# A four-layer graph attention kernel: the first stripe starts from the row maxima of 3 of its 8 chunks

## The diff under test

Stripe 0 of layer 0 becomes a two-part stripe. Its first 24 steps use the maxima of the first 24 blocks (3 chunks); after them the sums are taken out, and the other 40 steps use the maxima of all 64 blocks. The early sums are rescaled when both are joined. The row maxima of the blocks from 24 to 134 are now issued within the 64 steps of stripe 0: 40 of them in the first 18 steps, 71 in the rest. All scores of stripe 0 are written by ScalarE, where VectorE wrote 24 of the 64. The entity table is loaded at the head of ScalarE's DMA queue, ahead of `x`, and the loads of all adjacency chunks wait for it. The product that gives `s_col` moves behind row maximum 16. The stores of chunks 2 to 7 wait until the masking of the stripe has come to the chunk before the one before them.

```diff
+SPLIT0 = 24
+LATE_FROM = 18
...
     def by_relu(k):
         L, s, u = k // KT, k % KT // TS, k % TS
+        if L == 0 and s == 0:
+            return True
...
     def two_part(S):
-        return S >= NS and S % NS == 0
+        return S % NS == 0
+
+    def split_of(S):
+        return SPLIT0 if S == 0 else SPLIT
...
-    EARLY_TURN_AT = (58, 63)
+
+    def early_turn_at(S):
+        return (26, 28) if S == 0 else (58, 63)
+
+    def late_parts_at(S):
+        return 20 if S == 0 else 48
...
+        if S == 0:
+            jobs = [(n // TS, n % TS) for n in range(SPLIT0, TS + AHEAD0)]
+            soon = TS - SPLIT0
+            at = [i * LATE_FROM // soon if i < soon else LATE_FROM + (i - soon) * (TS - LATE_FROM) // (len(jobs) - soon)
+                  for i in range(len(jobs))]
+            return [job for job, t in zip(jobs, at) if t == u]
...
-            sp.dma_start(x_aug, ent.rearrange("(b p) f -> p b f", p=P)).then_inc(ent_in, 16)
...
             for g in range(CH):
+                if 1 < g < SB:
+                    sp.wait_ge(mask_done, SB * (g - 1))
                 store(g)
...
-            load(0)
             pool.memset(ident[:, :], 0.0).then_inc(ident_step, 1)
...
-            for g in range(1, SLOTS):
+            pool.wait_ge(ent_in, 16)
+            for g in range(SLOTS):
                 load(g)
...
         def _(act):
+            act.dma_start(x_aug, ent.rearrange("(b p) f -> p b f", p=P)).then_inc(ent_in, 16)
             act.dma_start(x_cur[:, :, :], x.rearrange("(b p) f -> p b f", p=P)).then_inc(x_in, 16)
...
-            for h in range(2):
-                copy_r2(0, h)
...
-                        if two_part(S) and u == SPLIT:
+                        if two_part(S) and u == split_of(S):
                             copy_acc(S, True)
...
-            dve.wait_ge(x_in, 16)
-            then(dve.tensor_tensor(big_tmp, x_cur[:, :, :], wide_rows(0, 0, NB), ALU.mult))
-            then(dve.tensor_reduce(s_col[:, 0, :], big_tmp, AX_X, ALU.add))
...
-            for n in range(AHEAD0):
+            for n in range(SPLIT0):
                 bytes_before(n)
-                row_maximum(n // TS, n % TS)
+                row_maximum(0, n)
                 if n == SB:
                     split_sums(0)
-                if n == TS - 1:
-                    prepare(0, TS - 1)
+                if n == 2 * SB:
+                    dve.wait_ge(x_in, 16)
+                    then(dve.tensor_tensor(big_tmp, x_cur[:, :, :], wide_rows(0, 0, NB), ALU.mult))
+                    then(dve.tensor_reduce(s_col[:, 0, :], big_tmp, AX_X, ALU.add))
+            prepare(0, SPLIT0 - 1)
...
                 if by_relu(k):
+                    if k == SPLIT0:
+                        pe.wait_ge(fill_copied, fill_no[("parts", version(0))] + 1)
                     pe.wait_ge(relu_score, relus_to[k])
...
-                            if u == LATE_PARTS_AT:
+                            if u == late_parts_at(S):
                                 parts_fill(version(S))
```

More of the change, by code:

```diff
@@ L77, in two_part @@
     def two_part(S):
-        return S >= NS and S % NS == 0
+        return S % NS == 0
+    def split_of(S):
+        return SPLIT0 if S == 0 else SPLIT
     def version(S, early=False):
-        L = S // NS
-        return S if L == 0 else S + L - (1 if two_part(S) and early else 0)
+        return S + S // NS + 1 - (1 if two_part(S) and early else 0)
     def version_of(k):
-        return version(k // TS, k % TS < SPLIT)
+        return version(k // TS, k % TS < split_of(k // TS))
     TURN_AT = (1, 3)
-    EARLY_TURN_AT = (58, 63)
+    def early_turn_at(S):
+        return (26, 28) if S == 0 else (58, 63)
+    def late_parts_at(S):
+        return 20 if S == 0 else 48
     PARTS_AT = 57
@@ L92, in build @@
     S1_AT, R2_AT = (59, 60), (61, 62)
-    LATE_PARTS_AT, LATE_R2_AT = 48, (49, 51)
+    LATE_R2_AT = (49, 51)
     HSUM_FROM = 38
@@ L110, in build @@
     count_fill(("parts", 0))
-    for name in ("s1", "r2"):
-        for h in range(2):
-            count_fill((name, 0, h))
+    for h in range(2):
+        count_fill(("s1", 0, h))
     for L in range(LAYERS):
@@ L122, in build @@
                 if two_part(S):
-                    if u in LAST_TROW_AT:
+                    if L > 0 and u in LAST_TROW_AT:
                         count_fill(("trow", L, NS - 1, LAST_TROW_AT[u]))
-                    if u == HSUM_FROM + SB - 1:
+                    if L > 0 and u == HSUM_FROM + SB - 1:
                         count_fill(("hsum", L))
-                    if u == LATE_PARTS_AT:
+                    if u == late_parts_at(S):
                         count_fill(("parts", version(S)))
-                    if u in LATE_R2_AT:
+                    if L > 0 and u in LATE_R2_AT:
                         count_fill(("r2", version(S), LATE_R2_AT.index(u)))
@@ L138, in build @@
                         count_fill(("r2", version(S + 1, True), r2_at.index(u)))
-                if two_part(S) and u in EARLY_TURN_AT:
-                    count_fill(("early turn", S, EARLY_TURN_AT.index(u)))
+                if two_part(S) and u in early_turn_at(S):
+                    count_fill(("early turn", S, early_turn_at(S).index(u)))
     for h in range(2):
@@ L470, in _ @@
                             x_to_sums(L + 1, c)
-                    if two_part(S):
+                    if two_part(S) and L > 0:
                         x_to_sums(L, NS - 1)
@@ L525, in copy_acc @@
             def copy_acc(S, early=False):
-                act.wait_ge(pv_done, TS * S + SPLIT if early else TS * (S + 1))
+                act.wait_ge(pv_done, TS * S + split_of(S) if early else TS * (S + 1))
                 if S > 0:
@@ L535, in copy_acc @@
                 if S < NS:
-                    act.wait_ge(den_done, TS // 2 * (S + 1))
+                    act.wait_ge(den_done, split_of(S) // 2 if early else TS // 2 * (S + 1))
                     act.activation(den_t, banks[:, 5, :], ACT.Copy)
@@ L540, in rescale @@
             def rescale(L):
-                act.wait_ge(rescale_in, L)
+                act.wait_ge(rescale_in, L + 1)
                 act.activation(e_small[:, 7, :], pr[:, 3, :], ACT.Exp).then_inc(rescale_done, 1)
@@ L604, in _ @@
                         if S > 0 and u == 0:
-                            if two_part(S - 1):
+                            if two_part(S - 1) and S - 1 > 0:
                                 copy_turned("early turn", S - 1, 1)
                             copy_acc(S - 1)
-                        if two_part(S) and u == SPLIT:
+                        if two_part(S) and u == split_of(S):
                             copy_acc(S, True)
@@ L621, in _ @@
                         if two_part(S):
-                            if u - 1 in LAST_TROW_AT:
+                            if L > 0 and u - 1 in LAST_TROW_AT:
                                 copy_t_row(L, NS - 1, LAST_TROW_AT[u - 1])
-                            if u - 1 == LATE_PARTS_AT:
+                            if u - 1 == late_parts_at(S):
                                 copy_parts(version(S))
                                 rescale(L)
-                            if u - 1 in LATE_R2_AT:
+                            if L > 0 and u - 1 in LATE_R2_AT:
                                 copy_r2(version(S), LATE_R2_AT.index(u - 1))
@@ L636, in _ @@
                                 copy_r2(version(S + 1, True), r2_at.index(u - 1))
-                        if two_part(S) and u - 1 == EARLY_TURN_AT[0]:
-                            copy_turned("early turn", S, 0)
+                        if two_part(S) and u - 1 in early_turn_at(S):
+                            copy_turned("early turn", S, early_turn_at(S).index(u - 1))
             S = NS * LAYERS
@@ L821, in score @@
                     dve.wait_ge(exp_done, k - 2)
-                if jb < 6 or SPLIT <= jb < SPLIT + 6:
+                if jb < 6 or split_of(S) <= jb < split_of(S) + 6:
                     dve.wait_ge(fill_copied, fill_no[("r2", v, 1)] + 1)
@@ L889, in rescale_sums @@
                 dve.wait_ge(fill_copied, fill_no[("early turn", S, 1)] + 1)
-                dve.wait_ge(rescale_done, S // NS)
+                dve.wait_ge(rescale_done, S // NS + 1)
                 then(dve.tensor_tensor(acc_sb[:, :, :], acc_sb[:, :, :], wide(e_small[:, 7, :], FA), ALU.mult))
@@ L937, in _ @@
                             score(k + LEAD)
-                        if L == 0:
-                            bytes_before(k + AHEAD0)
                         for to, n in row_maxima_at(L, s, u):
+                            if to < NS:
+                                bytes_before(TS * to + n)
                             row_maximum(to, n)
-                            if n == TS - 1 or two_part(to) and n == SPLIT - 1:
+                            if n == TS - 1 or two_part(to) and n == split_of(to) - 1:
                                 prepare(to, n)
@@ L1168, in add @@
                 L, S, jb = k // KT, k // TS, k % TS
```

(27 more changed lines are left out.)

## The program it belongs to

```python
Wh = item_embs @ W;  We = entity_embs @ W
scores = (Wh @ a1)[:, None] + (We @ a2)[None, :]
e = jnp.where(scores > 0, scores, ALPHA * scores)        # leaky relu
e = jnp.where(adj > 0, e, NEG_BIG)
attention = softmax(e, axis=1)
h_prime = attention @ entity_embs + item_embs
x = layernorm(x + elu(h_prime))
```

## Baseline

| quantity | value |
|---|---|
| median of 3 runs | 3570.82 us (3567.86 to 3572.43) |
| the profiled execution | 3571.21 us, span 3569.4 us |
| busy: TensorE, VectorE, ScalarE, GpSimd | 92%, 87%, 84%, 8% of the span |
| VectorE busy from 100 to 160 us | 60.00 of 60 us |
| TensorE busy from 100 to 160 us | 0.00 of 60 us |
| TensorE busy from 200 to 320 us | 120.00 of 120 us |

### Profiler output for the unedited kernel

How to read it: one execution, slowest core, us unless ns; L and a number is a source line. 1 busy time by engine, 2 the same in 40 slices (tenths; PEclk the granted TensorE clock), 3 DMA queues, 4 the chain that set the end, 5 groups by cost and what they waited for, 6 DMA issues and landing times.

```text
span 3569.4 us, 86048 instructions
## 1 busy us (share of the span) xinstructions
PE 3283.6 (92%) x36798; PEld 1467.6 (41%) x36798; DVE 3107.5 (87%) x4899; ACT 2981.0 (84%) x2997; POOL 280.0 (8%) x286
## 2 busy tenths in 40 slices
PE   3099999999999998999999999989999999998997
PEld 2033333333333333444444444334444444445776
DVE  4988888988888689899999997998999999978887
ACT  1088888888888888899999999988999999987675
POOL 2000110100100000000000000000000000000233
PEclk9599999999999999999999999999999999999998
DMA  9877877878775211122222212121221222223662
GB/s 142 153 112 115 121 117 119 119 116 122 117 109 96 96 49 61 65 78 72 72 72 72 72 72 72 60 72 60 72 72 72 72 72 84 72 78 142 220 246 83
DMA packets 118080, 347.43 MB, mean 97 GB/s; under 512 B 15296, under 2 KB 84928, under 8 KB 84928
## 3 DMA queue, kind: packets, MB, share of 16 engines
q1 hardware_dynamic: 48048, 272.71, 20.8%
q0 software_dynamic: 67584, 67.12, 20.7%
q10 hardware_dynamic: 2064, 2.10, 0.2%
HBM read 474.02 MB, written 69.21 MB: 152 GB/s over the span
## 4 chain that ended last, share of the span: by engine, by line
PE 53%; ACT 18%; issue 16%; DVE 11%; DMA 1%; POOL 0%; SPq 0%; DVEq 0%; ACTq 0%; POOLq 0%
PE banks L1176 21%; ACT prob L584 12%; PE banks L1163 12%; PE banks L1276 7%; PE banks L1184 6%; DVE scrap L752 4%; PE banks L1151 4%; ACT banks L573 4%; DVE banks L828 3%; DMA h_mem<-in_L_gnn_entity_embs 1%; PE banks L1071 1%; PE banks L1099 1%; ACT rows L496 1%; PE banks L1140 1%; PE banks L1061 0%
## 5 line engine op out<-in xcount | busy, mean ns | idle before, releaser
L752 DVE CUSTOM_DVE_ANT_0 scrap<-t_row,ring 128x1024 int8<-128x1024 f32 x1536 | 1815.9, 1222 | 8.9 <-ACT t_row L588 4.0
L1176 PE MATMUL banks<-prob,h_mem 128*64 128x512 f32 x6144 | 1620.8, 608 | 45.8 <-ACT prob L584 27.4
L584 ACT ACTIVATE prob<-banks,at_col 128x1024 f32<-128x1024 f32 x922 | 1024.1, 1112 | 187.8 <-PE banks L1163 182.8
L828 DVE SCALAR_TENSOR_TENSOR banks<-rows,nb_col 128x1024 f32<-128x1024 f32 x614 | 791.0, 1292 | 319.4 <-ACT prob L584 254.5
L1163 PEld LDWEIGHTS banks<-big_diag,ring 128*64 128x64 fp8e4 x24576 | 764.1, 110 | 681.2 <-issue 422.2
L573 ACT ACTIVATE banks<-rows,tb_col 128x1024 f32<-128x1024 f32 x922 | 1030.0, 1117 | 10.4
L1163 PE MATMUL banks<-big_diag,ring 128*64 128x128 bf16 x24576 | 972.5, 222 | 58.5 <-DVE banks L828 57.8
L584 ACT ACTIVATE prob<-banks,t_col 128x1024 f32<-128x1024 f32 x614 | 680.4, 1108 | 62.8 <-PE banks L1163 62.3
L1151 PEld LDWEIGHTS banks<-rows_sb,sel 3*128 3x128 bf16 x1844 | 86.5, 91 | 757.3 <-ACT banks L573 534.9
L1176 PEld LDWEIGHTS banks<-prob,h_mem 128*64 128x64 f32 x6144 | 307.1, 136 | 186.3 <-ACT prob L584 118.9
L1151 PE MATMUL banks<-rows_sb,sel 3*128 3x512 bf16 x1844 | 358.8, 386 | 2.7 <-ACT banks L573 1.7
(11 more groups left out here) (170 smaller groups left out, 976.4 us busy)
## 6 DMA issues: line engine op xcount, KB each, us to landing
ring<-mask_bytes SPq DMA_DIRECT2D x192, 1024.0 KB, 4.8
ring<-in_adj POOLq DMA_DIRECT2D x128, 512.0 KB, 12.0
mask_bytes<-ring SPq DMA_DIRECT2D x64, 1024.0 KB, 4.3
out_x<-x_cur SPq DMA_DIRECT2D x8, 256.0 KB, 3.7
prob<-in_L_gnn_a SPq DMA_DIRECT2D x6, 0.2 KB, 8.6
prob<-in_L_gnn_W SPq DMA_DIRECT2D x3, 16.0 KB, 8.2
x_cur<-in_x ACTq DMA_DIRECT2D x1, 0.2 KB, 22.2
prob<-in_L_gnn_U SPq DMA_DIRECT2D x1, 16.0 KB, 11.2
```

The costliest lines, as they stand in the source:

```text
L584: act.activation(prob[:, k % PROBS, :], z(k), ACT.Exp, bias=shift[:, lp, jb:jb + 1]).then_inc(exp_done, 1)
L752: dve.tensor_tensor_reduce(scrap[:, no % 2, :], t_row[:, W * c:W * c + W], chunk(g)[:, b, :], 1.0, -3.0e38, ALU.subtract, ALU.max, part_ma ...
L828: dve.scalar_tensor_tensor(out=z(k), in0=rows[:, S % 2, 0, :], scalar=nb_col[:, lp, jb:jb + 1], in1=rows[:, v % 2, 1, :], op0=ALU.max, op1 ...
L1176: last = pe.matmul(banks[F * h:F * h + F, 6, :], x_aug[:, jb, :], prob[:, k % PROBS, BANK * h:BANK * h + BANK], start=fresh, stop=False, s ...
```

## Timing with the edit

Run time went down by 1.9%.

| | before | after |
|---|---|---|
| median | 3570.12 us (4 runs, 3567.86 to 3572.43) | 3503.96 us (4 runs, 3502.55 to 3507.08) |
| ratio | | 0.9814, 95% interval 0.9802 to 0.9826 |
| span of the profiled execution | 3569.4 us | 3503.3 us |

The change saves 66.2 us, 1.9%.

What follows compares the result with a forecast made beforehand. One chain from table load to VectorE's maxima bounds the kernel until stripe 0, then TensorE to the stripe's end. Start 72 us earlier, less 13 and 3, is 56; some 3 us left for chunk waits: 3518 us, between 3506 and 3535.

Steps and rivals of the forecast that it cites:

- the price of the scores that move to ScalarE: In stripe 0, 24 moved scores add two matmuls each on TensorE: at 395 ns at most 19 us, pipelined perhaps 13.
- the time to the table: Before stripe 0, VectorE's 19.1 us wait for the entity table, from 26.05 to 45.16 us, goes: about 20 us.
- a reserve of 3 us for chunk waits: Some 3 us kept back from the 56 us gain for waits on chunks.
- The product for s_col moves without a gain: Ahead of stripe 0, the 8.9 us product moves between maxima, still on VectorE, and gains nothing.
- 40 maxima leave the chain at 1.30 us: 52 us: Before stripe 0, 40 of the 55 maxima from 93.07 to 164.65 us leave VectorE's chain, saving 52 us.
- Turning and rescaling the early sums adds 3 us: Within stripe 0, the early turn and rescaling give back about 3 us.
- VectorE's 111 maxima fit into the stripe: In stripe 0, 111 maxima need 144 us at 1.30, within about 148; late offsets should be there near step 20.
- the strongest counter-case: Chunk loads fall behind maxima, TensorE stands at step 20 and late in stripe 0: 3580 us; chance of slower 0.04.
- The gain lasts to the end: After stripe 0, later stripes stay limited by TensorE, so the gain should last to the end: 3518 us.

## Review

### Why the prediction was right in its mechanism and too small in its size

The main cause: the first step of stripe 0 no longer waits for 40 of the 64 row maxima, which saves 52.2 us of VectorE's time in front of it, and the entity table loaded first starts the whole chain 22.5 us earlier. TensorE had no step to work on in these stretches, and from the first step on it is the limit of layer 0 (busy for 1014 of 1025 us from stripe 1 to the layer's end, and a few matmuls more in stripe 0 made that stripe longer at once). So of the 77.0 us by which the first exponential comes earlier only 12.1 us are given back, inside stripe 0. With the load order alone undone the kernel took 3530.8 us instead of 3504.0, and stripe 0 ended 21.9 us later; with 8 more maxima in front of the first step it took 3515.1 us, and stripe 0 ended 11.9 us later.

The forecast was a gain of about 53 us, to 3518 us; it was 66 us, to 3504. The step that failed is the price of the scores that move to ScalarE: charged at 13 us, measured at 7.4 us. With it the time to the table was 2.5 us short, a reserve of 3 us for chunk waits was not used, and 2.4 us of dropped copies were left out. Point by point:

- *The table, loaded first, lands before the weights are ready: 20 us.* Right in kind, 22.5 us in size. The forecast took the weights' readiness of the kernel before, 26.05 us, as the new start; the weights, too, came earlier, and the last copy of them ended at 22.8 us. The table had landed by about 14 us, so the start was set by the weights and no longer by the table.
- *The product for s_col moves without a gain.* Right: it stands between two maxima with its 8.9 us (71.76 to 80.67), still in front of the first step.
- *40 maxima leave the chain at 1.30 us: 52 us.* Right: the stretch from the factor's product to the reduction over the maxima shrank from 119.5 to 67.3 us, by 52.2 us.
- *What the moved scores let fall at the start was not priced.* With no score of VectorE in the stripe, ScalarE no longer copies two score rows that only VectorE used, and they drop out of the way to the first exponential: 2.4 us more.
- *The moved scores add two matmuls each to TensorE, perhaps 13 us.* This is the term most mis-sized: it was 7.4 us. The forecast started from the mean duration of one of these matmuls, 395 ns, twice for each score, and took off a third by guess for pipelining. But the two run side by side, and what counts is the distance to the next matmuls, 0.32 us, or 7.7 us for 24 scores. With this part alone put into the kernel before, that kernel became slower by 7.2 us (3577.8 us), its stripe 0 longer by 7.4 us, and eight steps took 17.97 us instead of 17.01.
- *Turning and rescaling the early sums adds 3 us.* A little low: the stripe is longer by 4.7 us beyond the moved scores, 2.5 of them for the turning, 1.2 for copying the sums out, 0.6 for filling in the offsets a second time; the last 0.4 arise in the first three steps and are not explained.
- *VectorE's 111 maxima fit into the stripe, and the late offsets, those from the maxima of all 64 blocks, are there near step 20.* Right: the maxima of all 64 blocks were reduced at 144.1 us, the offsets refilled at 150.7, around step 20, and TensorE did not wait for them at step 24. VectorE was done with all 111 maxima 14.4 us before it was needed for stripe 1.
- *Some 3 us for waits on chunks.* There were none; VectorE's list of waits up to the end of stripe 0 holds no transfer of a chunk. Even with the byte stores not held back (3507.3 us) no maximum waited for a chunk, though the loads then slowed from 106 to 90 GB/s. So the strongest counter-case, that loads behind the table starve the maxima, did not occur.
- *The gain lasts to the end.* Right for layer 0, where the 64.9 us stay within 0.1 us through seven stripes. Over layers 1 to 3 the distance goes to 61.7 and then to 66.1 us, in three stretches where the clock granted to TensorE differs between the two executions: 3.1 us are lost in layer 1's first stripe (clock 0.95 after, 1.00 before), 1.7 won in layer 2's (0.99 against 0.96) and 3.0 in layer 3 (0.92 against 0.91). So the last 1.2 us of the gain go with the clock and with no work that the edit changes; the forecast had no term for it, and they fell on the side of the gain by luck. What makes the clock fall in one of these stretches and not in another is open.

The sum with the measured sizes: 22.5 + 52.2 + 2.4 - 7.4 - 4.7 = 65.0 us, and 1.2 us in the later layers. Nearly all errors lay on the same side, since the gains were rounded down and the costs up, and the range was too narrow on the fast side for that.

### What to carry to other kernels

Look at the serial chain in front of the first work of the engine that paces the rest. Here a delay in it came out whole at the end of the stripe (21.8 us at the start, 21.9 at the end). Starting that engine on a part of the inputs and joining the parts later pays as long as the deferred work fits beside it, here 111 maxima in a stripe with 14.4 us to spare. Price added matmuls by the distance between starts in the timeline and not by their durations: two that run side by side cost 0.32 us and not 0.79. When a cost term and a reserve are both guesses, don't round both the same way.

### What the runs showed of the hardware that was not expected

Loading the entity table after `x`, on another queue and beside the chunk loads, took 37.0 us from issue to landing in the kernel before. Issued first, with the chunk loads held back, the same table took 13.4 us in the kernel after, and `x`, issued behind it on the same queue, 24.2 us instead of 22.2.

The chunk loads alone moved 106 GB/s of what they write (kernel before, 45 to 75 us). With stores beside them, from 95 to 155 us, they moved 4.64 MB, 77 GB/s, and the stores 6.29 MB, 105 GB/s. So the sum rises to 182 GB/s, but each store takes something from the loads.

TensorE's granted clock was at its lower level when stripe 0 began, in both kernels: 0.50 to 0.54 over the 8 us from the first exponential (176 to 184 us before, 99 to 107 after), behind a stretch in which TensorE stood idle for most of the time (busy for 4.6 of 82 us before, for 3.4 of 37 after), and 1.00 from there to the stripe's end. Later it fell for a few microseconds at a time, and at other places in other executions. In one place TensorE waited 1.41 us for a score in two kernels alike: in the changed kernel the clock stayed at 1.00 and the eight matmuls behind the wait took 1.88 us; with 8 more maxima in front it fell, and the same eight took 3.54 us. Such falls make the differences of 1 to 3 us between the kernels in layers that no edit touched.
